# Loads and stores cut into quarters and paced by GpSimd in a row-attention kernel

**Profiler page.** One profiled execution on the slowest core, in us unless ns is written; L12 is line 12 of the kernel. 1 busy time (PEld: TensorE's weight loads), 2 busy tenths in 40 slices (PEclk: granted clock), 3 DMA queues, 4 the chain that ended last, 5 costly groups with the idle time before them and its releaser, 6 DMA issues.

```text
span 267.4 us, 13412 instructions
## 1 busy us (share of the span) xinstructions
PE 228.6 (86%) x5655; PEld 176.0 (66%) x5655; DVE 198.8 (74%) x435; ACT 165.3 (62%) x259; POOL 205.1 (77%) x267
## 2 busy tenths in 40 slices
PE   7658999996899897997997897899989979998850
PEld 3446877675676675875875675676757768776630
DVE  2747888885878785886885786787868858888651
ACT  2356777677456676473777574676775737777420
POOL 3345599989578888596799676799897948999953
PEclk9999999999999999797999999999999979999997
DMA  4990002355553545545155554245555566222535
GB/s 118 265 286 1 6 2 83 86 158 159 159 149 98 150 105 156 147 146 165 21 164 151 160 159 130 77 120 161 158 161 159 154 175 189 77 78 63 143 94 157
DMA packets 67338, 34.67 MB, mean 130 GB/s; under 512 B 1232, under 2 KB 67280, under 8 KB 67280
## 3 DMA queue, kind: packets, MB, share of 16 engines
q1 hardware_dynamic: 66560, 33.56, 44.7%
q10 hardware_dynamic: 720, 0.26, 0.4%
HBM read 17.04 MB, written 16.78 MB: 126 GB/s over the span
## 4 chain that ended last, share of the span: by engine, by line
PE 44%; POOL 28%; issue 15%; DVE 8%; DMA 2%; ACT 1%; POOLq 1%; DVEq 0%; ACTq 0%
POOL res L279 12%; POOL X_lo L272 10%; PE banks L517 7%; PE xT_ps L434 7%; PE vr_ps L532 6%; PE banks L486 5%; PE vr_ps L470 3%; PE banks L455 3%; PE vr_ps L471 3%; PE banks L452 3%; PE vr_ps L472 3%; DVE records L628 3%; POOL x_scale L241 2%; PE banks L453 2%; POOL prob L263 2%
## 5 line engine op out<-in xcount | busy, mean ns | idle before, releaser
L279 POOL TENSOR_TENSOR res<-gated,x_tok 128x512 f32<-128x512 f32 x64 | 80.2, 1275 | 2.2 <-DVE gated L684 2.0
L272 POOL TENSOR_TENSOR X_lo<-X,X_hi 128x512 f16<-128x512 f32 x64 | 74.2, 1160 | 8.9 <-ACT X_hi L351 8.8
L360 ACT ACTIVATE t<-banks,h_col,t_scale 128x512 f32<-128x512 f32 x64 | 49.6, 775 | 36.2 <-PE banks L455 36.0
L373 ACT COPY X_tok<-vr_ps 128x512 f32<-128x512 f32 x64 | 37.2, 583 | 47.4 <-PE vr_ps L532 47.4
L684 DVE SCALAR_TENSOR_TENSOR gated<-banks,o_scale,X_tok 128x512 f32<-128x512 f32 x64 | 45.1, 746 | 25.1 <-PE banks L517 25.1
L673 DVE TENSOR_TENSOR V<-vr_ps,bv_scaled 128x512 f32<-128x512 f32 x64 | 43.7, 683 | 11.0 <-PE vr_ps L472 10.9
L517 PE MATMUL banks<-V,probT 32*32 32x128 f32 x2048 | 37.2, 279 | 14.8 <-issue 12.6
L628 DVE BATCH_NORM_STATS2 records<-xT_ps 128x6 f32<-128x512 f32 x64 | 41.5, 687 | 11.1 <-PE xT_ps L434 11.1
L471 PE MATMUL vr_ps<-w_lo,X_hi 128*128 128x128 f16 x256 | 46.5, 220 | 2.9 <-issue 2.9
L472 PE MATMUL vr_ps<-w_hi,X_lo 128*128 128x128 f16 x256 | 46.6, 220 | 2.0 <-issue 2.0
L470 PE MATMUL vr_ps<-w_hi,X_hi 128*128 128x128 f16 x256 | 46.8, 221 | 0.0
(11 more groups left out here) (66 smaller groups left out, 322.3 us busy)
## 6 DMA issues: line engine op xcount, KB each, us to landing
x_tok<-in_x SPq DMA_DIRECT2D x32, 512.0 KB, 4.4
out_x<-res SPq DMA_DIRECT2D x32, 512.0 KB, 5.3
w_in<-in_L_conv_wq ACTq DMA_DIRECT2D x1, 64.0 KB, 2.2
w_in<-in_L_conv_wk ACTq DMA_DIRECT2D x1, 64.0 KB, 3.9
w_in<-in_L_conv_wv ACTq DMA_DIRECT2D x1, 64.0 KB, 3.2
bv_rows<-in_L_conv_bv ACTq DMA_DIRECT2D x1, 64.0 KB, 3.1
b_in<-in_L_conv_bk ACTq DMA_DIRECT2D x1, 0.5 KB, 3.5
```

Source lines behind the costliest of these rows:

```text
L272: nc.gpsimd.tensor_tensor(by_quarter(X_lo[:, n % HB, half(h)]), in_tiles(X[:, n % XB], h), by_quarter(X_hi[:, n % HB, half(h)]), ALU.subtr ...
L279: nc.gpsimd.tensor_tensor(res[:, n % RB, tiles(h)], gated[:, n % RB, tiles(h)], x_tok[:, n % TK, tiles(h)], ALU.add).then_inc(res_ready[h], 1)
L360: nc.scalar.activation(t[:, n % TB, half(h)], t_ps[h], ACT.Identity, bias=h_col[:], scale=t_scale[:]).then_inc(t_ready[h], 1)
```

**Starting point.**

- time, median of three runs (lowest to highest): 269.55 us (268.45 to 271.94)
- profiled execution: its own time / its span: 269.11 us / 267.4 us
- busy: PE / DVE / ACT / POOL: 228.6 / 198.8 / 165.3 / 205.1 us
- mean granted TensorE clock: 0.974 of full speed
- loads of x: 32, 512 KB each, issue to landing: median 4.4 us
- stores of out: 32, 512 KB each, issue to landing: median 5.3 us
- moved by DMA, 30 to 60 us / 60 to 90 us: 74 / 142 GB/s
- PE busy, 30 to 60 us / 60 to 90 us: 29.30 / 25.70 us

**Computes.**

```python
def _L0_conv_ref(x, wq, bq, wk, bk, wv, bv):
    q = jnp.einsum('bhwc,cf->bhwf', x, wq) + bq
    k = jnp.einsum('bhwc,cf->bhwf', x, wk) + bk
    v = jnp.einsum('bhwc,cf->bhwf', x, wv) + bv
    attn = jnp.einsum('bhwc,bhvc->bhwv', k, q)
    attn = jax.nn.softmax(attn, axis=-1)
    out = jnp.einsum('bhwv,bhvc->bhwc', attn, v)
    return out * x
# _gn: group norm over 32 groups of 4 channels, per image
# x is (32, 32, 32, 128) float32: images, rows, places in a row, channels
return x + _L0_conv_ref(_gn(x), wq, bq, wk, bk, wv, bv)
```

**Change tried.** A load or a store becomes four transfers of two of the eight token tiles (128 KB each), and the semaphores count 64 per image in place of 16. After four images loaded at the start, SP goes step by step with POOL: two quarters of the load of image i+4 and of the store of image i-4 follow when `X_lo` of image i is made, and one quarter of each (the store then of image i-3) follows each half of the sum of image i-3.

```diff
+def quarter(part):
+    return slice(part * TILES // 4, (part + 1) * TILES // 4)
@@
-            def load(n):
-
-                wait_halves(sp, xT_ready, done(n - TK))
-                wait_halves(sp, res_ready, done(n - TK))
-                sp.dma_start(x_tok[:, n % TK], x_v[n]).then_inc(x_loaded[n % TK], 16)
-
-            def store(n):
-                wait_halves(sp, res_ready, done(n))
-                sp.dma_start(out_v[n], res[:, n % RB]).then_inc(stored[n % RB], 16)
-
-            load(0)
+            def load(n, part):
+
+                if n < IMAGES:
+
+                    wait_halves(sp, xT_ready, done(n - TK))
+                    wait_halves(sp, res_ready, done(n - TK))
+                    sp.dma_start(x_tok[:, n % TK, quarter(part)],
+                                 x_v[n][:, quarter(part)]).then_inc(x_loaded[n % TK], 16)
+
+            def store(n, part):
+                if 0 <= n < IMAGES:
+                    sp.wait_ge(res_ready[part // 2], done(n))
+                    sp.dma_start(out_v[n][:, quarter(part)], res[:, n % RB, quarter(part)]).then_inc(stored[n % RB], 16)
+
+            for part in range(4):
+                load(0, part)
 
             sp.wait_ge(w_loaded, 16 * 5)
-            for n in range(1, TK):
-                load(n)
-            load(8)
-            load(9)
-            for i in range(10, 32):
-                load(i)
-                store(i - 10)
...
+            for n in range(1, 4):
+                for part in range(4):
+                    load(n, part)
+
+
+            for i in range(IMAGES + 4):
+                for part, semaphore in ((0, Xlo_ready[1]), (1, Xlo_ready[0])):
+                    if i < IMAGES:
+                        sp.wait_ge(semaphore, done(i))
+                    load(i + 4, part)
+                    store(i - 4, part)
+                for part, semaphore in ((2, res_ready[1]), (3, res_ready[0])):
+                    wait(sp, semaphore, min(done(i - 3), IMAGES))
+                    load(i + 4, part)
+                    store(i - 3, part)
@@
-                wait(pool, stored[n % RB], n // RB * 16)
+                wait(pool, stored[n % RB], n // RB * 64)
@@
-                    pe.wait_ge(x_loaded[n % TK], (n // TK + 1) * 16)
+                    pe.wait_ge(x_loaded[n % TK], (n // TK + 1) * 64)
```

More of the change, by code:

```diff
@@ L217, in _ @@
             for n in range(RB):
-                sp.wait_ge(stored[n], 16 * len(range(n, IMAGES, RB)))
+                sp.wait_ge(stored[n], 64 * len(range(n, IMAGES, RB)))
         @block.gpsimd
```

**Effect.** New time over old: 0.9385, so faster.

The changed kernel took 253.38 us at the median of 4 runs (251.96 to 254.62), the kernel before 269.67 us (268.45 to 271.94): a ratio of 0.9385, 95% interval 0.930 to 0.947. The profiled execution has a span of 252.5 us against 267.4.

What follows compares the result with a forecast made beforehand. POOL was taken to bound the kernel at 6.66 us a step, with 29 us of excess over some 24 steps from late TensorE instructions; three quarters won gives 269.6 - 21 = 248 us, with 8 chances in 10 for 241 to 262 us.

Steps and rivals of the forecast that it cites:

- What bounds the kernel: Steps with few loads: POOL has almost no idle time and bounds the kernel there, at 6.66 us a step.
- the excess of about 1.2 us a step over 24 steps: Steps with whole loads and stores: 7.85 - 6.66 = 1.19 us a step, 29 us over some 24 steps, all there is to win.
- TensorE's instructions come late behind bursts: TensorE's small matmuls: pauses of up to 2.2 us taken to be its own instructions arriving late behind bursts of 1 MB.
- the pacing rests the DMA: Loads and stores in each step: pairs of 256 KB, no burst above 512 KB, and DMA rests between them.
- Three quarters of the excess, 21 us: Share of the excess taken as won, since half an image each way still goes out at once: 269.6 - 21 = 248 us.
- single loads of 512 KB near 39 and 46 us: Early loads of the kernel before, said to bring no pause of TensorE like those behind bursts of 1 MB.
- The way to slower: Each burst disturbs a fetch whatever its size; three pause TensorE 1.6 us a step, not 1.2: 279 us; slower by over 2%: 0.04.

**Why the prediction was right, and where it was not.**

The main cause: TensorE's own instructions come by DMA, in blocks of 256, and a block that is asked for near a deep backlog of loads and stores comes late more often. In the kernel before, SP handed over a load and a store of 512 KB each within 1.0 us, over 1,024 packets of 512 bytes were outstanding (issued and not yet moved) for 40% of the time, a block waited 3.40 us at the median, and TensorE paused 22.1 us in all at the ends of 17 of 30 blocks. In the changed kernel eight issues of 128 KB need about 4 us of SP's time or more, the backlog stayed below that mark all the time, a block waited 1.79 us at the median, and the pauses are 9.9 us. With whole transfers of 512 KB, load and store 3.9 us apart, the kernel took 258.51 us (257.36 to 258.62); with the same transfers back to back, 280.66 us in the quickest of four runs. These two differ only in when the store goes out, and so in how much is outstanding at once. That is the number that shows it.

- **What bounds the kernel: borne out as far as the runs go.** The forecast was that POOL, at 6.66 us a step, would bound it if TensorE did not pause, and that the excess of about 1.2 us a step over 24 steps was all there was to win. The steps went from 7.78 to 7.07 us; POOL's wait for the next image's records fell from 26.9 to 9.5 us (60 to 225 us of the span). No run came down to 6.66 us; the shortest mean step was 7.05 us.
- **That TensorE's instructions come late behind bursts: right.** It was a guess then; in the steps of eight traces 76 of 76 gaps of over 0.7 us lie at the end of a block of 256 instructions, and writing only a quarter of each store, all else kept, took the span from 267.4 to 254.5 us. The burst isn't the only source of late blocks: in the changed kernel three of 30 blocks still waited over 3 us, and with load and store together, and with a quarter of each store, one block waited 3.8 and 3.9 us with no other packet moving.
- **That the pacing rests the DMA and so brings the win: wrong.** The step that failed is that the quarters go out in pairs at three moments of a step, so that "no burst is above 512 KB, and DMA rests between them". The pacing was not needed: with the transfers cut in four but issued in one row at the old moments, the kernel took 255.53 us, and 254.24 us beside 256.75 us of the changed kernel on another chip. What spaces the quarters is the price of an issue on SP, 0.4 to 0.5 us each.
- **Three quarters of the excess, 21 us: too much.** It came to 63%: 17.0 us of 24 x (7.78 - 6.66) = 26.9 us. The forecast had leaned on single loads of 512 KB near 39 and 46 us that seemed to bring no pause. There was one of 0.7 us at the block's end at 50 us, and the kernel with load and store 3.9 us apart had 11.4 us of pauses with bursts of only 512 KB. The changed kernel still has 9.9 us.
- **A term that was missing: the clock.** In the kernel before, three stretches of 3.4 us in the steps were granted 1.2 GHz, from 106.8, 123.9 and 216.1 us on, each within 1.4 us of the end of a pause of TensorE of over 2 us (which ended at 105.5, 122.6 and 216.4 us); two more such pauses, which ended at 66.8 and 146.1 us, brought none. The kernel after has none in its steps. They cost up to 3 x 1.7 = 5.1 us, which with 22.1 - 9.9 = 12.2 us of pauses makes 17.3 us, against 17.0 us measured. The split between the two is an estimate, and it doesn't come out as well elsewhere: with the transfers cut in four but issued at the old moments there were 14.5 us fewer pauses and none of these stretches, which makes 19.6 us, and the steps took 17.4 us less.
- **The start, which the forecast took as unchanged, cost 2.6 us in the profiled execution.** The first image's transposes began at 5.87 us in place of 5.14, and took 1.94 us in place of 1.07 (the two lines below). The later beginning goes with the cut of the first load: 5.65 to 6.01 us in four executions with quarters, 5.14 to 5.50 in four without. The longer transposes are not the change but TensorE's clock: the changed kernel's 128x512 matmuls took 634 ns until its trace first records the full clock, at 16.4 us, and 379 ns from then on, while the kernel before has that record at 4.4 us. Two executions of one kernel, with the transfers only cut, had it at 16.7 and 4.5 us, with transposes of 1.94 and 1.06 us, and came to X_lo of image 7 at 61.31 and 59.93 us. What sets that moment stays open.
- **The way to slower** was that each burst disturbs a block whatever its size, so that three bursts a step are worse than one. It did not happen. A slower kernel was near all the same, at another place: the same two whole transfers together, moved to the moment of X_lo, took 280.66 us in the quickest run, 8 to 11 us above runs of the kernel before on that chip of 269.21 to 272.61 us.

The first transposes in the kernel before, then in the kernel after (start, us, instruction):

```profile
5.14 1.07 PE L434 MATMUL xT_ps<-ident,x_tok 128*128 128x128 f32 x8 [0.45 <-DMA x_tok<-in_x]
```

```profile
5.87 1.94 PE L441 MATMUL xT_ps<-ident,x_tok 128*128 128x128 f32 x8 [1.03 <-DMA x_tok<-in_x]
```

The window of the kernel before that holds one of the slow stretches (its row: busy us of each engine, granted clock, DMA share, GB/s), and the steps of the kernel after:

```profile
216.00:220.00 4.00, 3.59 (x56) 3.39 (x58) 1.64 (x3) 0.23 (x1) 0.59 (x2) 0.57 0.79 228
```

```profile
90.00:120.00 30.00, 27.88 (x718) 22.57 (x716) 25.47 (x55) 21.21 (x34) 26.64 (x34) 1.00 0.53 148
120.00:150.00 30.00, 29.00 (x778) 22.59 (x776) 26.08 (x57) 21.00 (x34) 27.66 (x36) 1.00 0.56 158
```

A clock of 0.57 over 4 us, with POOL all but idle, against 1.00 throughout.

**What to carry to other kernels.**

When TensorE stops in the midst of a run of small matmuls and the profile names no partner, number its instructions: if the gaps lie 256 apart, its instructions are probably late, and the transfers in flight at that moment are the first thing to look at. Here it was enough to issue a transfer of 512 KB as four of 128 KB, since one issuer then hands work over about as fast as the DMA engines move it; a load and a store in different phases of the step did nearly as well. Where a large burst is placed can matter as much as its size, and it can be tried by moving one line.

**What the runs showed of the hardware.**

- A block of TensorE's 256 instructions waited 0.8 to 2.2 us with no other packet moving (two of 45 such blocks 3.8 and 3.9 us) and up to 5.1 us in the bursts of 1 MB of the kernel before; there the wait grew by 1.2 us per 1,000 outstanding packets of 512 bytes. Often nearly a whole burst moved first: of the 2,048 packets of a load and a store, 1,853 and 2,040 moved between the request and the block at 61 and 67 us. With the transfers cut or apart, the wait showed no relation to what was outstanding at the request (correlation -0.20 to 0.18).
- The Trainium skill, "DMA: Bandwidth & Descriptors", section "Queues, rings and completion order", has a DMA engine take turns between its queues packet by packet (a packet there is a group of descriptors, not a 512-byte record of the trace). I take it that by that rule a block on a queue of its own would hardly wait for the backlog; the trace of the kernel before differs, with 1.2 us more per 1,000 outstanding packets, and the measurement decides. What in the path holds the block back, no run here shows.
- An issue on SP mostly took 0.37 to 0.53 us (now and then 1 us or more), for 128 KB as for 512 KB, so that smaller transfers from one issuer let a backlog grow more slowly: 4.1 us for 1 MB in eight transfers, 1.0 us in two.
- Long pauses went with a second price in TensorE's clock: nine stretches of 3.4 us at 1.2 GHz in the profiled execution of the slowest kernel, three in that of the kernel before, all within 1.4 us of the end of a pause of 1.9 us or more, and none in the steps of the kernels whose longest pause was 1.6 us or less. The same clock differed between executions of one kernel at the start: the full clock was first recorded at 4.4 to 4.7 us in three executions and at 16.4 to 17.5 us in five.
